# One chunk of item rows per group fetched row by row from two other engines' queues instead of by GpSimd's indirect gather

### What does this kernel compute?

```python
# N = 4096 nodes, DEG = 64 neighbours each, D = 128; tables of 100000 rows
e = item_emb[uv_adjacency]          # 4096 x 64 rows of 512 bytes
r = rating_emb[ratings]             # 5 ratings
p = user_emb[nodes]
x = relu(concatenate([e, r], axis=-1) @ w1 + b1)
x = relu(x @ w2 + b2)
pb = broadcast_to(p[:, None, :], x.shape)
a = relu(concatenate([x, pb], axis=-1) @ wa1 + ba1)
a = relu(a @ wa2 + ba2)
logits = (a @ wa3 + ba3)[..., 0]
attn = softmax(logits, axis=-1)
return einsum('nk,nkd->nd', attn, x)
```

### Which lines change?

In every group but the first, the last chunk (128 item rows) of the last tile is no longer gathered by GpSimd. It goes into a buffer of its own, `gathered_x`, by 128 transfers of one row each: 44 from SP, 11 at each of its four points, and 84 from ScalarE's queue, six in each of 14 rounds between its activations. Row numbers, of users too, are multiplied by 512 on VectorE first, and the tables are addressed as bytes; ScalarE reads its offsets into registers 30 at a time. SP loads the ratings ahead of its item rows at its third point. The first group's user rows get a buffer of their own, and the loads of the second group's users wait for their offsets only. TensorE transposes the users one round later.

```diff
-R_PT, R_PCOPY, R_PW, R_PX = 11, 11, 12, 13
-R_USER0, R_USER1 = 14, 4
-R_ONEHOT = 1
+R_PT, R_PCOPY, R_PW, R_PX = 12, 12, 13, 14
+R_USER0, R_USER1 = 15, 4
+R_ONEHOT = 2
 R_OUT = 1
 H_MAX, H_SUB, H_EXPSUM, H_NORM, H_ATTN = 4, 5, 6, 7, 0
 USER_ROWS = 32
-USERS = 100000
+USERS, ITEMS = 100000, 100000
+ROW_BYTES = 4 * D
+R_HALF0, R_HALF1, R_XOFF = 8, 13, 15
+X_TILE, X_CHUNK = GT - 1, CPT - 1
+X_PHASE = 11
+X_SP = GQ * X_PHASE
+X_AFTER = (2, 1, 1, 2)
+X_ROUND = sum(X_AFTER)
+X_ACT = P - X_SP
+X_ROUNDS_PER_LOAD = 5
...
+        gathered_x = sb("gathered_x", [P, D])
+        nidx_row, user_off = sb("nidx_row", [1, P], I32), sb("user_off", [1, P], I32)
+        xidx_row, x_off = sb("xidx_row", [1, P], I32), sb("x_off", [1, P], I32)
+        user_bytes = user_emb.bitcast(U8).rearrange("n d -> (n d)")
+        item_bytes = item_emb.bitcast(U8).rearrange("n d -> (n d)")
+        user_rows0, user_rows = sb("user_rows0", [P, D]), sb("user_rows", [P, D])
...
+        def has_x(g):
+            return not isinstance(g, int) or 0 < g < GROUPS
+        def load_offsets(engine, offsets, table_rows):
+            return nc.values_load_multi_w_load_instructions(
+                offsets, [engine], min_val=0, max_val=ROW_BYTES * (table_rows - 1),
+                skip_runtime_bounds_check_because="row numbers of the table, times a row's bytes")[1]
+        def row_at(table_bytes, offset):
+            return table_bytes[bass.ds(offset, ROW_BYTES)].rearrange("(a d) -> a d", a=1)
...
+            def load_xidx(g):
+                col = X_TILE % QT * CPT + X_CHUNK
+                with nc.allow_non_contiguous_dma(reason="row numbers of one chunk"):
+                    sp.dma_start(xidx_row[:], edge_idx[g, X_TILE // QT, :, col:col + 1]
+                                 .rearrange("p a -> a p")).then_inc(s_xidx_row, 16)
             def load_users(part):
                 at = USER_ROWS * part
-                picked = nc.values_load_multi_w_load_instructions(
-                    nidx_row[0:1, at:at + USER_ROWS], [mybir.EngineType.SP], min_val=0,
-                    max_val=USERS - 1,
-                    skip_runtime_bounds_check_because="node indices name rows of the table")[1]
-                for k, user in enumerate(picked):
-                    sp.dma_start(user_rows[at + k:at + k + 1, :], user_emb[bass.ds(user, 1), :]
-                                 ).then_inc(s_user[part], 16)
+                offsets = load_offsets(mybir.EngineType.SP, user_off[0:1, at:at + USER_ROWS], USERS)
+                for k, offset in enumerate(offsets):
+                    sp.dma_start(user_rows[at + k:at + k + 1, :].bitcast(U8),
+                                 row_at(user_bytes, offset)).then_inc(s_user[part], 16)
+            def load_items(part):
+                at = X_PHASE * part
+                offsets = load_offsets(mybir.EngineType.SP, x_off[0:1, at:at + X_PHASE], ITEMS)
+                for k, offset in enumerate(offsets):
+                    sp.dma_start(gathered_x[at + k:at + k + 1, :].bitcast(U8),
+                                 row_at(item_bytes, offset)).then_inc(s_x_sp, 16)
...
+            load_nidx(1)
...
             load_ratings(0)
             for q in range(1, GQ):
                 load_idx(0, q)
-            load_nidx(1)
-            sp.wait_ge(s_ut, 1)
-            sp.wait_ge(s_nidx_row, 16)
+            sp.wait_ge(s_user_off, 1)
             load_users(0)
             load_users(1)
...
             def group(g, _):
                 more = group_live(g, 0) and group_live(g, -1)
                 users_more = group_live(g, 0) and group_live(g, -2)
-                for q in range(GQ):
-                    if more:
-                        sp.wait_ge(s_t, done(g, QT * q + QT - 1, 0))
-                        load_idx(g + 1, q)
-                    if q == 0 and group_live(g, 2):
-                        sp.wait_ge(s_out_c, g - 1)
-                        sp.dma_start(out[g - 2], out_rows[:]).then_inc(s_out, 16)
-                    if q == 2 and more:
-                        wait_counted(s_ut, staged, g, isinstance(g, int) and g + 2)
-                        if users_more:
-                            wait_counted(s_nidx_row, listed, g, isinstance(g, int) and (g + 2) * 16)
-                        wait_counted(s_onehot, encoded, g, isinstance(g, int) and g * GQ + GQ)
-                        load_ratings(g + 1)
-                    if q >= 2 and users_more:
-                        load_users(q - 2)
-                    if q < 2 and more:
-                        load_users(q + 2)
-                    if q == 1 and users_more:
-                        load_nidx(g + 2)
-                if not isinstance(g, int):
-                    sp.reg_add(staged, staged, 1)
-                    sp.reg_add(listed, listed, 16)
-                    sp.reg_add(encoded, encoded, GQ)
+                if more:
+                    sp.wait_ge(s_t, done(g, QT - 1, 0))
+                    wait_counted(s_user_off, halves, g, lambda g: 2 * (g + 1))
+                    load_idx(g + 1, 0)
+                if group_live(g, 2):
+                    sp.wait_ge(s_out_c, g - 1)
+                    sp.dma_start(out[g - 2], out_rows[:]).then_inc(s_out, 16)
+                if users_more:
+                    load_nidx(g + 2)
+                    count(halves, 1, g)
+                if more:
+                    if not (isinstance(g, int) and g == 0):
+                        wait_counted(s_x_off, listed, g, lambda g: g)
+                    load_xidx(g + 1)
+                    count(listed, 1, g)
+                    load_users(2)
+                if has_x(g):
+                    load_items(1)
+                if more:
+                    sp.wait_ge(s_t, done(g, 2 * QT - 1, 0))
+                    load_idx(g + 1, 1)
+                    load_users(3)
+                if has_x(g):
+                    load_items(2)
+                if more:
+                    sp.wait_ge(s_t, done(g, 3 * QT - 1, 0))
+                    wait_counted(s_onehot, encoded, g, lambda g: g * GQ + GQ)
+                    load_idx(g + 1, 2)
+                    load_ratings(g + 1)
+                    count(encoded, GQ, g)
+                if has_x(g):
+                    load_items(3)
+                if users_more:
+                    sp.wait_ge(s_nidx, 16)
+                    wait_counted(s_ut, staged, g, lambda g: g + 2)
+                    wait_counted(s_user_off, halves, g, lambda g: 2 * (g + 2) - 1)
+                    load_users(0)
+                    count(staged, 1, g)
+                    count(halves, 1, g)
+                if more:
+                    sp.wait_ge(s_t, done(g, 4 * QT - 1, 0))
+                    load_idx(g + 1, 3)
+                if users_more:
+                    load_users(1)
+                if more:
+                    sp.wait_ge(s_nidx, 16)
+                    wait_counted(s_x_off, listed, g, lambda g: g + 1)
+                    load_items(0)
...
-            gather(user_rows[:], user_emb, nidx[:, 0:1]).then_inc(s_user0, 16)
+            gather(user_rows0[:], user_emb, nidx[:, 0:1]).then_inc(s_user0, 16)
...
                     for c in range(CPT):
+                        if has_x(g) and (r, c) == (X_TILE, X_CHUNK):
+                            continue
...
+            def load_item_offsets(r):
+                at = X_SP + X_ROUND * r
+                size = min(X_ROUND * X_ROUNDS_PER_LOAD, P - at)
+                return at, load_offsets(mybir.EngineType.Activation, x_off[0:1, at:at + size], ITEMS)
+            def load_items(part, r, stage):
+                at, offsets = part
+                first = X_SP + X_ROUND * r + sum(X_AFTER[:stage])
+                for row in range(first, min(first + X_AFTER[stage], P)):
+                    act.dma_start(gathered_x[row:row + 1, :].bitcast(U8),
+                                  row_at(item_bytes, offsets[row - at])).then_inc(s_x_act, 16)
             def group(g, rounds):
+                part = None
                 for r in range(rounds):
+                    if has_x(g) and r % X_ROUNDS_PER_LOAD == 0 and X_SP + X_ROUND * r < P:
+                        part = load_item_offsets(r)
+                    items = has_x(g) and X_SP + X_ROUND * r < P
                     if r % HT == H_EXPSUM and softmax_live(g, r):
                         act.wait_ge(s_sub, softmaxes(g, r))
                         nc.scalar.activation(expo[:], shifted[:], ACT.Exp).then_inc(s_exp, 1)
...
                         act.wait_ge(s_l1, done(g, r, LAG_L1))
                         nc.scalar.activation(x1_hi[:, (r - LAG_L1) % 2, :], ps_l1[:], ACT.Relu
                                              ).then_inc(s_x1_hi, 1)
+                    if items:
+                        load_items(part, r, 0)
                     if live(g, r, LAG_L2):
                         act.wait_ge(s_l2, done(g, r, LAG_L2))
                         nc.scalar.activation(x2[:, (r - LAG_L2) % X2_SLOTS, :], ps_l2[:],
```

(80 more changed lines are left out.)

### What does the profiler show before the change?

How to read it: one execution, slowest core, us unless ns; L and a number is a source line. 1 busy time by engine, 2 the same in 40 slices (tenths; PEclk the granted TensorE clock), 3 DMA queues, 4 the chain that set the end, 5 groups by cost and what they waited for, 6 DMA issues and landing times.

```text
span 2621.1 us, 45265 instructions
## 1 busy us (share of the span) xinstructions
PE 2432.6 (93%) x9923; PEld 1472.0 (56%) x9923; DVE 1997.7 (76%) x3355; ACT 1353.2 (52%) x2210; POOL 1948.9 (74%) x2053
## 2 busy tenths in 40 slices
PE   5799999999999999999999999999999999999997
PEld 3466655555555555555555555555555555555553
DVE  4488777777777777877877777778778777777787
ACT  2455555555555555555555555555555555555553
POOL 7777777777777777777777777777777777777772
PEclk9899999999999999999999999999999999999998
DMA  3222212222222222122222222222222222222210
GB/s 96 59 59 62 60 55 60 60 59 59 58 56 61 60 59 61 55 60 61 59 60 59 57 60 61 59 60 56 60 60 59 60 57 58 60 59 60 60 53 20
DMA packets 105388, 154.39 MB, mean 59 GB/s; under 512 B 57895, under 2 KB 67182, under 8 KB 105086
## 3 DMA queue, kind: packets, MB, share of 16 engines
q0 software_dynamic: 65568, 134.41, 18.7%
q1 hardware_dynamic: 39646, 18.43, 3.8%
HBM read 150.58 MB, written 2.10 MB: 58 GB/s over the span
## 4 chain that ended last, share of the span: by engine, by line
POOL 66%; issue 22%; PE 8%; SPq 2%; POOLq 1%; DVE 1%; DMA 1%; ACT 0%; DVEq 0%
POOL gathered L327 66%; SPq L254 1%; PE ps_a L673 1%; PE ps_l L640 1%; PE ps_l L579 1%; PE ps_a L579 1%; PE ps_t L622 1%; PE ps_bc L691 1%; POOLq L341 1%; PE ps_lg L655 0%; DMA rating_rows<-in_rating_emb 0%; PE ps_a L675 0%; PE ps_l L642 0%; DVE weighted L489 0%; SPq L249 0%
## 5 line engine op out<-in xcount | busy, mean ns | idle before, releaser
L327 POOL DMA_INDIRECT gathered<-in_item_emb,idx x2048 | 1947.6, 951 | 624.3 <-issue 623.4
L381 ACT ACTIVATE x_hi<-ps_l 128x512 fp32r<-128x512 f32 x512 | 305.3, 596 | 662.5 <-PE ps_l L642 662.5
L515 DVE SCALAR_TENSOR_TENSOR a_lo<-ps_a,a_hi 128x512 fp32r<-128x512 f32 x512 | 353.3, 690 | 308.0 <-ACT a_hi L389 306.3
L640 PE MATMUL ps_l<-e,w_f 128*128 128x512 f32 x1024 | 527.1, 597 | 0.8 <-DVE x_lo L500 0.8
L673 PE MATMUL ps_a<-x,wa_f 128*128 128x512 f32 x1024 | 522.2, 591 | 0.6 <-DVE a_lo L515 0.6
L500 DVE SCALAR_TENSOR_TENSOR x_lo<-ps_l,x_hi 128x512 fp32r<-128x512 f32 x512 | 352.6, 689 | 147.8 <-ACT x_hi L381 142.5
L484 DVE COPY e<-ps_t 128x512 f32<-128x512 f32 x512 | 351.9, 687 | 136.0 <-PE ps_t L622 129.9
L385 ACT ACTIVATE x<-ps_l,b_col 128x512 f32<-128x512 f32 x512 | 351.6, 687 | 196.8 <-PE ps_l L579 165.1
L622 PE MATMUL ps_t<-cst,gathered 128*128 128x128 f32 x2048 | 325.8, 282 | 129.5 <-DMA gathered<-in_item_emb,idx 123.4
L642 PE MATMUL ps_l<-onehot,rating_st 128*128 128x512 f32 x512 | 408.9, 799 | 0.0
L675 PE MATMUL ps_a<-ind,user_st 128*128 128x512 f32 x512 | 407.9, 797 | 0.0
(11 more groups left out here) (60 smaller groups left out, 2233.4 us busy)
## 6 DMA issues: line engine op xcount, KB each, us to landing
user_rows<-in_user_emb SPq DMA_DIRECT2D x3968, 0.5 KB
gathered<-in_item_emb,idx POOLq DMA_INDIRECT x2048, 2.5
rate_raw<-in_ratings SPq DMA_DIRECT2D x128, 80.0 KB
idx<-in_edge_idx SPq DMA_DIRECT2D x128, 8.0 KB
x<-in_node_of_edge SPq DMA_DIRECT2D x1, 2048.0 KB, 13.9
out_rows_dram<-out_rows SPq DMA_DIRECT2D x32, 64.0 KB
nidx_row<-in_node_idx SPq DMA_DIRECT2D x31, 0.5 KB
w_f<-in_w SPq DMA_DIRECT2D x1, 128.0 KB, 2.2
```

Source lines behind the costliest of these rows:

```text
L327: return nc.gpsimd.indirect_dma_start(out=dst, out_offset=None, in_=table, in_offset=bass.IndirectOffsetOnAxis(ap=index, axis=0))
L515: nc.vector.scalar_tensor_tensor(a1_lo[:, k, :], ps_a1[:], 0.0, a1_hi[:, k, :], ALU.max, ALU.subtract).then_inc(s_a1_lo, 1)
L640: nc.tensor.matmul(ps_l1[:], w1_f[:, 0, :], e[:, t % 2, :], start=True, stop=False)
```

### How long did it take before?

| what | before |
|---|---|
| time, median of 3 | 2621.91 us |
| the profiled execution | 2622.91 us, span 2621.1 us |
| PE busy | 2432.6 us (93%), granted clock 0.993 of full |
| DVE busy | 1997.7 us (76%) |
| ACT busy | 1353.2 us (52%) |
| POOL busy | 1948.9 us (74%) in 2053 instructions |
| busy in 1000 to 1080 us | PE 75.30, DVE 62.13, ACT 41.95, POOL 60.66 of 80 us, 64 gathers |
| the chain that ended last | POOL 66%, issue 22%, PE 8%, SPq 2%, the rest 1% or less each |

### Faster or slower?

Slower: a run takes 4.1% more time than it did.

The changed kernel takes 2730.47 us (median of 4 runs, 2728.55 to 2732.18) against 2621.83 us: ratio 1.0414, 95% interval 1.0396 to 1.0432. It is 109 us slower.

What follows compares the result with a forecast made beforehand. The prediction took GpSimd's gathers to bound the kernel, 80 us a group; removing 31 saves 39 us, giving 2583, plus 5 us for delays not absorbed: 2588 us, range 2579 to 2680.

Steps and rivals of the forecast that it cites:

- What bound the kernel before: GpSimd's gathers bound the kernel: 64 a group at 1.25 us each, 80 us, with TensorE close behind at 75.3 us busy.
- The gain: On GpSimd's path, 31 gathers of 1.25 us fall away, 39 us in all, giving 2583 us.
- SP's budget of 75 us a group: SP's queue: 172 x 0.34 for rows, 172 x 0.07 for register reads and 4 us for other loads, within 78.7 us.
- The rows: On SP, a row falls from 0.41 to 0.34 us, perhaps 0.27, with the multiplication gone; 172 rows a group.
- The register reads: On SP, reading offsets into registers costs 0.07 us a value, for 172 values a group.
- All else: SP's other loads take 4 us a group.
- ScalarE: the mechanism: ScalarE's reads of 30 registers, 2.1 us at once, three times a group, delay TensorE a little; 5 us on the whole.
- The way to the slower side: On SP, a row stays at 0.41 us, so a group takes 87 us instead of 80: about 2840 us.
- The milder way: ScalarE's transfers delay its activations so that TensorE needs 83 us a group: about 2700 us.
- The user rows' second buffer and the ratings' order: Both act off the path, as no wait for them stands in GpSimd's rows; no size given.

### Why was the prediction wrong?

The forecast was 2588 us with 66% for faster; the kernel takes 2730 us. The main cause is SP's queue: with its 44 item rows and their four register reads left out, and nothing else, the kernel takes 2621 us instead of 2730. With them it has 84.4 us of work in a group where GpSimd's gathers need 79 and took 80.2 before. SP waited 300 us for TensorE before, and waits 12 us in the changed kernel: it is late for nearly all its work. TensorE waits 80.6 us for the rows fetched one by one, and through the slots that it frees GpSimd waits 156.0 us, where it waited 0.9.

- **What bound the kernel before: right.** GpSimd's 64 gathers of 1.25 us set the group. With the last one gone and no row fetched in its place the kernel takes 2593 us against 2620. The gain was sized at 39 us and is 27: 8 of the 12 missing are the other gathers, at 955 instead of 951 ns each, for a reason that stays open; the rest wasn't traced.
- **The step that failed: SP's budget of 75 us a group, "just enough" for the 78.7 that the gathers would leave.** SP needs 84.4. The budget had three terms.
  - The rows: right. The forecast was 0.34 us each and 0.34 was measured; 4 lots of 10.7 and 4 of 3.5 us are 57 us, against 58 forecast.
  - The register reads: priced at 0.07 us a value, 12 us. Each is one instruction with a length of its own: four of 32 users at 2.1 us, and the four of 11 items at 1.35, 2.55, 2.54 and 2.57 us, 17.4 us together. The price by the value came from dividing one gap of 2.3 us ahead of 32 rows by 32, which can't tell a fixed cost from one by the value.
  - All else: 4 us forecast, 84.4 - 57 - 17.4 = 10 us found. The transfers in it (indices, ratings, output, lists) are 4.4 us, near the forecast; not counted were 2.5 us at the branch of the loop over groups, and the 3 us that remain, in register and semaphore instructions and the gaps between.
- **Why the item reads are long: where they begin.** 11 values from position 0 take 1.35 us, from 11, 22 or 33 2.54 to 2.57 us. With every lot begun at a multiple of 16 values, the same rows and the same number of reads, the four take 1.43 us each and the kernel 2631 us instead of 2730. The old layout is most of the loss, but not all: SP's queue still takes 81.1 us a group, and that kernel is 8 us slower than the kernel before beside it (2623 us). Quick reads alone don't make the change a gain; the profile before had only reads of 32 values at 0, 32, 64 and 96, all of 2.1 us.
- **ScalarE: the mechanism was right, the size was not.** Its reads were to delay TensorE a little, with 5 us on the whole. With SP out of the way they and the 84 rows cost 28 us. The three reads were taken for 2.1 us each; they take 2.4, 6.7 and 1.8 us, and behind the long one TensorE stands still for 3.8 us of every group. With SP's item rows left out in both, laying the offsets out anew took the kernel from ratio 1.0004 to 0.9909. The transfers hardly cost: with them, and no slow read, the ratio is 0.9909, and 0.9897 with neither rows nor reads.
- **The way to the slower side** was named, with SP the limit, but hung on a row that stays at 0.41 us. The row did fall to 0.34; the register reads and the work between did the harm. The sum left only 3.7 us of 78.7 free, and for its last term, 4 us, no row had been read. The milder way, TensorE at 83 us a group through ScalarE, gives 2622 + 31 x 3 = 2715 and not about 2700; it is not what happened, as with all of ScalarE's rows and reads left out the kernel still takes 2713 us.
- **The user rows' second buffer and the ratings' order** were put off the path. No run varied them, so that stays unshown.

The Trainium skill, "Runtime: NRT & Kernel Launch", section "Instruction fetch mechanics", gives about 200 ns for each register of a TENSOR_LOAD, even in bulk. The trace agrees for reads that begin badly (22 values take 4.77 us and 11 take 2.55: 0.20 us for each further value), and not for the others, where the measurement decides: 22 values take 1.81 us and 11 take 1.35, 0.04 us for each further one.

### What carries over to other kernels?

A queue that only issues transfers has a budget like an engine. Read it from the trace instruction by instruction (rows, register reads, the loop's branch) and look at its waits: SP's 300 us of waiting in 31 groups were all the room there was, 10 us a group. The cheaper user rows added 128 x 0.07 = 9, and 44 rows with four reads need 44 x 0.34 + 9.0 = 24, some 5 too many. Where a read into registers is cut into lots, begin each at a position that was measured to be quick. From such a position one long read is cheaper than two short ones here (22 values in 1.81 us, 11 in 1.35). And keep long register reads out of an engine that others wait for every few microseconds.

### What did the runs show of the hardware that was not expected?

- A bulk read of int32 values into registers took, from good starts (value 0 and other multiples of 16), 1.32 to 1.53 us for 11 values, 1.81 for 22 and about 2.06 for 32; from value 11, 22 or 33, 2.54 to 2.67 us for 11; from value 22, about 4.77 us for 22; from value 74, 6.7 us for 30. The same 30 values took 2.35 us after moving to a multiple of 16. The start at 44 was quick (2.36 us for 30) and so was 104 (1.8 us for 24); all quick starts are multiples of 4 values, 16 bytes, and no slow one is. How the tensors lie in memory wasn't varied on its own, and no other starts were tried, so the exact rule stays open.
- At the closing branch of SP's loop 2.48 us pass in which nothing is recorded, and one packet of the instruction queue moves in them. The Trainium skill, "Runtime: NRT & Kernel Launch", section "Instruction fetch mechanics", says that a taken branch out of the fetched window has to load its target first; the pause and the packet fit that, but no run here changed the code's size, so it isn't shown.
- TensorE's clock fell after a wait that the change brings; one such stretch was read. After it had waited 2.13 us for `gathered_x`, stretches of the kernel after read (us, then busy us of PE, PEld, DVE, ACT, POOL, granted clock, DMA share, GB/s):

```profile
1003.00:1005.00 2.00, 2.00 (x5) 1.38 (x5) 1.02 (x3) 0.92 (x2) 1.70 (x2) 0.50 0.22 67
...
1008.00:1012.00 4.00, 4.00 (x20) 1.87 (x19) 3.91 (x8) 1.44 (x3) 2.96 (x3) 1.00 0.18 53
```

  0.50 is the lower level, 1.2 GHz, and 1.00 the upper, 2.4 GHz; a matmul of `ps_l` (128x512) that takes 0.39 us at the upper took 0.63 at the lower. The page's busy time of TensorE rose by 42 us with the same instructions, at a mean clock of 0.954 after 0.993.
